# Relu inputs of four tiles ahead of the products, and a second ScalarE product in every other group

## The edit

- The relu's inputs of all four tiles come from eight matmuls of 16 columns of their own, into a free part of bank 1, ahead of the tiles' matmuls; those are 384 columns wide now, no longer 400.
- ScalarE makes one relu of 64 columns per group; the hidden values lie in two buffers.
- In odd groups ScalarE multiplies tile 2 as well as tile 3, tile 2 first. VectorE has three products in even groups and two in odd ones. The waits follow.

```diff
@@ -215,6 +215,11 @@
         turned2 = bank[1].bitcast(BF16)[:, 0:G * P].rearrange("p (j w) -> p j w", j=G)
         y = psum[:, 2 * 512:8 * 512].rearrange("p (j a w) -> p j a w", j=3, a=2)
         place = (0, 1, 0, 2)
+        hidden_p = bank[1][:, 256:256 + 16 * G]
+
+        def vector_products(cc, g):
+
+            return 5 * NG // 2 * cc + 5 * (g // 2) + 3 * (g % 2)
 
         def zrow(b, w):
 
@@ -639,43 +644,46 @@
             def step2(i, b, c, s):
                 at = behind(i, b, c, s, 1)
                 if at:
-                    relu2(at, 0)
-                    relu2(at, 1)
+                    relu2(at)
                 if behind(i, b, c, s, 0):
                     n = c * NG + s
                     act.wait_ge(sem("transposed2"), n + 1)
                     after(act, sem("column2"), G * (n - 1))
                     copy(tz_b[:, s % 2, :, 0:2, :].rearrange("p j s e -> p j (s e)"), turned01)
                     copy(tz_b[:, s % 2, :, 2, :], turned2).then_inc(sem("transposed_copied2"), 1)
-                if at:
-                    relu2(at, 2)
                 nxt = next_split(b, c, s)
                 if nxt and s % 2 == 0:
                     split_high(*nxt)
                 elif nxt:
                     split_mid(*nxt)
                 if at:
-                    relu2(at, 3)
                     _, _, cc, g = at
                     n = cc * NG + g
-                    act.wait_ge(sem("relu2"), G * n + 4)
+                    act.wait_ge(sem("relu2"), n + 1)
                     after(act, sem("summed2"), 2 * n)
+                    if g % 2:
+                        act.wait_ge(sem("column2"), G * n + 3)
+                        scale_tile(g, 2).then_inc(sem("act_wide2"), 1)
                     act.wait_ge(sem("column2"), G * n + 4)
-                    by_hidden = [t.rearrange("p a (o k) -> p a o k", k=16) for t in
-                                 (prod[:, 3].rearrange("p (a o) -> p a o", a=2), y[:, place[3], :, 0:NA])]
-                    for k in range(16):
-                        ins = act.activation(by_hidden[0][:, :, :, k], by_hidden[1][:, :, :, k], ACT.Copy,
-                                             scale=hid[:, 0, 48 + k:49 + k])
-                    ins.then_inc(sem("act_product2"), 1)
+                    scale_tile(g, 3).then_inc(sem("act_product2"), 1)
                 if s == 2 and not (isinstance(c, int) and c in (0, NCH)):
                     tanh2(1 - b, c - 1)
 
-            def relu2(at, j):
+            def scale_tile(g, j):
+
+                to, of = [t.rearrange("p a (o k) -> p a o k", k=16) for t in
+                          (prod[:, j].rearrange("p (a o) -> p a o", a=2), y[:, place[j], :, 0:NA])]
+                for k in range(16):
+                    ins = act.activation(to[:, :, :, k], of[:, :, :, k], ACT.Copy,
+                                         scale=hid[:, g % 2, 16 * j + k:16 * j + k + 1])
+                return ins
+
+            def relu2(at):
 
                 _, _, cc, g = at
-                act.wait_ge(sem("hidden2"), G * (cc * NG + g) + j + 1)
-                act.activation(hid[:, 0, 16 * j:16 * (j + 1)], y[:, place[j], 1, 3 * P:NB], ACT.Relu
-                               ).then_inc(sem("relu2"), 1)
+                act.wait_ge(sem("hidden2"), cc * NG + g + 1)
+                after(act, sem("product2"), vector_products(cc, g - 1) if g else vector_products(cc, 0) - 2)
+                act.activation(hid[:, g % 2, 0:16 * G], hidden_p, ACT.Relu).then_inc(sem("relu2"), 1)
 
             def tanh2(b, c):
 
@@ -797,12 +805,14 @@
 
                 at = behind(i, b, c, s, 1)
                 if at:
+                    hidden(at)
                     columns(at, 0)
                 if behind(i, b, c, s, 0):
                     n = c * NG + s
                     if s % 2 == 0:
                         pe.wait_ge(sem("split2"), c * NV + s // 2 + 1)
                     after(pe, sem("transposed_copied2"), n)
+                    after(pe, sem("relu2"), n)
                     for j in range(G):
                         for q in range(3):
                             to = turned01[:, j, q * P:(q + 1) * P] if q < 2 else turned2[:, j]
@@ -812,25 +822,38 @@
                 if at:
                     columns(at, 1)
 
+            def hidden(at):
+
+                _, _, cc, g = at
+                pe.wait_ge(sem("transposed_copied2"), cc * NG + g + 1)
+                for j in range(G):
+                    for q in range(2):
+                        ins = pe.matmul(hidden_p[:, 16 * j:16 * (j + 1)], tz_b[:, g % 2, j, 2],
+                                        wz[q][:, NA + NB + 3 * P:NA + 2 * NB], start=(q == 0), stop=(q == 1))
+                ins.then_inc(sem("hidden2"), 1)
+
             def columns(at, half):
 
                 _, _, cc, g = at
-                m = cc * NG + g
-                if half == 0:
-                    pe.wait_ge(sem("transposed_copied2"), m + 1)
+                m, done = cc * NG + g, vector_products(cc, g)
                 for j in range(2 * half, 2 * half + 2):
 
                     if j == 3:
                         after(pe, sem("act_product2"), m)
+                    elif j == 2:
+                        pe.wait_ge(sem("product2"), done + 1)
+                    elif j == 1:
+                        after(pe, sem("product2"), done - g % 2)
+                    elif g % 2:
+                        pe.wait_ge(sem("product2"), done)
                     else:
-                        after(pe, sem("product2"), 3 * m + (0, -1, 1)[j])
+                        after(pe, sem("act_wide2"), NG // 2 * cc + g // 2)
                     rows_ = [tz_b[:, g % 2, j, q] for q in range(3)]
                     for r in range(2):
                         for q in range(2):
-                            ins = pe.matmul(y[:, place[j], 1, 0:NB], rows_[1 + r],
-                                            wz[q][:, NA + r * NB:NA + (r + 1) * NB],
+                            ins = pe.matmul(y[:, place[j], 1, 0:NA], rows_[1 + r],
+                                            wz[q][:, NA + r * NB:NA + r * NB + 3 * P],
                                             start=(r == 0 and q == 0), stop=(r == 1 and q == 1))
-                    ins.then_inc(sem("hidden2"), 1)
                     for q in range(2):
                         ins = pe.matmul(y[:, place[j], 0, 0:NA], rows_[0], wz[q][:, 0:NA],
                                         start=(q == 0), stop=(q == 1))
@@ -1275,19 +1298,25 @@
                     dve.wait_ge(sem("q_steps2"), 2 * c + 2)
                     tt(q, q, temp[1], ALU.add).then_inc(sem("ready2"), 1)
 
-            def product(n, j):
+            def product(n, g, j):
 
                 dve.wait_ge(sem("column2"), G * n + j + 1)
-                dve.wait_ge(sem("relu2"), G * n + j + 1)
+                dve.wait_ge(sem("relu2"), n + 1)
                 tt(prod[:, j].rearrange("p (a o k) -> p a o k", a=2, k=16),
                    y[:, place[j], :, 0:NA].rearrange("p a (o k) -> p a o k", k=16),
-                   hid[:, 0, 16 * j:16 * (j + 1)].unsqueeze(1).unsqueeze(1).broadcast_to([P, 2, 24, 16]), ALU.mult
-                   ).then_inc(sem("product2"), 1)
-
-            def sum_pair(n, b, g, q):
-
-                dve.wait_ge(sem("product2"), 3 * n + 2 + q)
-                if q:
+                   hid[:, g % 2, 16 * j:16 * (j + 1)].unsqueeze(1).unsqueeze(1).broadcast_to([P, 2, 24, 16]),
+                   ALU.mult).then_inc(sem("product2"), 1)
+
+            def sum_pair(cc, b, g, q):
+
+                n, done = cc * NG + g, vector_products(cc, g)
+                if q == 0:
+                    dve.wait_ge(sem("product2"), done + 2)
+                else:
+                    if g % 2:
+                        dve.wait_ge(sem("act_wide2"), NG // 2 * cc + g // 2 + 1)
+                    else:
+                        dve.wait_ge(sem("product2"), done + 3)
                     dve.wait_ge(sem("act_product2"), n + 1)
                 dve.tensor_reduce(eo[b][:, G * g + 2 * q:G * g + 2 * q + 2, :].rearrange("p j w -> p (j w)"),
                                   prod[:, 2 * q:2 * q + 2].rearrange("p j (o k) -> p (j o) k", k=16),
@@ -1299,13 +1328,16 @@
                     _, bb, cc, g = at
                     n = cc * NG + g
                     after(dve, sem("summed2"), 2 * n - 1)
-                    product(n, 0)
-                    if not (isinstance(cc, int) and cc == 0 and g == 0):
-                        sum_pair(n - 1, bb if g else 1 - bb, (g - 1) % NG, 1)
-                    product(n, 1)
-                    after(dve, sem("summed2"), 2 * n)
-                    product(n, 2)
-                    sum_pair(n, bb, g, 0)
+                    product(n, g, 0)
+                    if g:
+                        sum_pair(cc, bb, g - 1, 1)
+                    elif not (isinstance(cc, int) and cc == 0):
+                        sum_pair(cc - 1, 1 - bb, NG - 1, 1)
```

(7 more changed lines are left out.)

## The computation

```python
h = 2.0 ** 0.5 * jax.nn.relu(emb @ W1 / 10.0 ** 0.5)
w = (h @ W2 / 16.0 ** 0.5).reshape(E, 7, MUL, MOUT)
wa_s, wb_s, wa_g, wb_g, wc, wd, we = [w[:, i] for i in range(7)]
s_out = PW_S * (jnp.einsum('eu,euw->ew', xs, wa_s) + INV_SQRT3 * jnp.einsum('eui,ei,euw->ew', xv, y1, wb_s))
...
v_out = PW_V * (INV_SQRT3 * jnp.einsum('eu,ek,euw->ewk', xs, y1, wc) + INV_SQRT3 * jnp.einsum('eui,euw->ewi', xv, wd) + jnp.einsum('eui,ea,iak,euw->ewk', xv, y2, W3J121, we))
...
return jax.ops.segment_sum(edge_ftr, edge_dst, num_segments=N)
```

## Where the time went without the edit

| what | value |
|---|---|
| median of three runs | 12,687.44 us |
| the profiled execution | 12,693.71 us |
| its span | 12,691.9 us |
| PE (matmul) busy | 3973.5 us, 31% |
| DVE (VectorE) busy | 5000.0 us, 39% |
| ACT (ScalarE) busy | 3117.6 us, 25% |
| POOL (GpSimd) busy | 9030.8 us, 71% |

### Profiler output for the unedited kernel

The page is one execution under the profiler, slowest core; times in us unless marked ns, Lnnn a source line. Parts: engine busy times, 40 slices in busy tenths (PEclk is TensorE's granted clock), DMA queues, the critical chain, the costliest instruction groups (busy, mean ns, idle before and its releaser), DMA issues.

```text
span 12691.9 us, 88183 instructions
## 1 busy us (share of the span) xinstructions
PE 3973.5 (31%) x21586; PEld 2299.5 (18%) x21586; DVE 5000.0 (39%) x9782; ACT 3117.6 (25%) x10327; POOL 9030.8 (71%) x9050
## 2 busy tenths in 40 slices
PE   2299988000000003666666666500000012000000
PEld 2155544000000002333333333300000001000000
DVE  9533322211111125999999999811010111010101
ACT  0043433000000004777777777600000000000000
POOL 6777776677777777667667667477777776777776
PEclk9966755555555557999999999855555555555555
DMA  3145533011111111111111111011111111111111
GB/s 117 24 57 65 74 52 45 17 27 30 26 29 27 26 33 23 28 29 27 25 29 29 24 29 29 15 24 28 25 28 25 28 21 25 25 28 25 28 25 26
DMA packets 933334, 411.32 MB, mean 32 GB/s; under 512 B 765754, under 2 KB 903751, under 8 KB 932670
## 3 DMA queue, kind: packets, MB, share of 16 engines
q1 hardware_dynamic: 655994, 264.32, 9.7%
q0 software_dynamic: 276928, 142.45, 8.0%
HBM read 236.20 MB, written 169.99 MB: 32 GB/s over the span
## 4 chain that ended last, share of the span: by engine, by line
POOL 53%; issue 23%; DVE 13%; PE 5%; ACT 4%; DMA 1%; DVEq 1%; ACTq 0%; POOLq 0%; SPq 0%
POOL zin L437 35%; POOL ea L437 5%; ACT prod L667 4%; POOL fetched L437 4%; DVE prod L1282 3%; DVE att L1292 3%; PE psum L830 3%; DVE fetched L1292 3%; POOL spread L442 2%; POOL dst_rows L437 2%; POOL att L437 2%; POOL qtemp L437 2%; DVE zout L1042 2%; DVE zin L1067 1%; PE psum L835 1%
## 5 line engine op out<-in xcount | busy, mean ns | idle before, releaser
L437 POOL DMA_INDIRECT zin<-table,idx x6272 | 6091.3, 971 | 2020.6 <-issue 1900.3
L830 PE MATMUL psum<-wz,tz 128*128 128x400 bf16 x6272 | 1487.8, 365 | 1134.2 <-DVE prod L1282 1132.6
L1042 DVE TENSOR_TENSOR_SCAN zout<-psum,carry,zin 128x56 f32<-128x56 f32 (+1 forms) x1792 | 409.3, 310 | 3559.1 <-DMA zin<-table,idx 3559.1
L560 ACT ACTIVATE tz<-psum 128x512 bf16<-128x512 bf16 (+4 forms) x1205 | 856.5, 757 | 2725.7 <-PE psum L853 2121.1
L753 PE MATMUL psum<-ident,carry 128*32 128x128 f32 (+1 forms) x5 | 2.0, 401 | 4152.0 <-DVE carry L1046 4152.0
L667 ACT ACTIVATE prod<-psum,hid 128x48 f32<-128x48 f32 x6272 | 1262.2, 391 | 100.7 <-PE psum L835 80.5
L1282 DVE TENSOR_TENSOR prod<-psum,hid 128x768 f32<-128x768 f32 x1176 | 1081.2, 946 | 229.9 <-ACT hid L677 196.5
L830 PEld LDWEIGHTS psum<-wz,tz 128*128 128x128 bf16 x6272 | 597.4, 104 | 1755.3 <-DVE prod L1282 1264.8
L437 POOL DMA_INDIRECT ea<-table,src_idx x728 | 688.9, 946 | 221.8 <-issue 221.8
L835 PE MATMUL psum<-wz,tz 128*128 128x384 bf16 x3136 | 834.2, 350 | 0.0
L753 PEld LDWEIGHTS psum<-ident,carry 128*32 128x32 f32 (+1 forms) x5 | 0.5, 106 | 4152.8 <-DVE carry L1046 4152.8
(11 more groups left out here) (242 smaller groups left out, 6679.6 us busy)
## 6 DMA issues: line engine op xcount, KB each, us to landing
rows<-zout SPq DMA_DIRECT2D x112, 896.0 KB, 3.8
zin<-table,idx POOLq DMA_INDIRECT x6272, 2.4
rows<-zout SPq DMA_DIRECT2D x28, 952.0 KB, 3.8
spread<-ea SPq DMA_DIRECT2D x33, 784.0 KB
zin<-in_a SPq DMA_DIRECT2D x28, 896.0 KB, 10.3
zin<-spread SPq DMA_DIRECT2D x28, 896.0 KB, 16.5
dst_rows<-spread SPq DMA_DIRECT2D x28, 896.0 KB
ea<-table,src_idx POOLq DMA_INDIRECT x728
```

What stands on the lines that cost most here:

```text
L437: return pool.indirect_dma_start(out=dst, out_offset=None, in_=src, in_offset=bass.IndirectOffsetOnAxis(ap=index, axis=0))
L560: return act.activation(dst, src, ACT.Copy)
L830: ins = pe.matmul(y[:, place[j], 1, 0:NB], rows_[1 + r], wz[q][:, NA + r * NB:NA + (r + 1) * NB], start=(r == 0 and q == 0), stop=(r == 1 ...
L1042: ins = scan(o[:, :, f], marks[:, cols(c)], src[:, :, f], carry[:, f:f + 1], op0, op1)
```

## Measured

The kernel now needs 2.0% more time.

The kernel takes 12,951.67 us (four runs, 12,930.62 to 12,954.74) against 12,689.24 us before: a ratio of 1.0204, 95% interval 1.0186 to 1.0221. It is slower by 12,951.67 - 12,689.24 = 262.4 us, or 262.4 / 196 = 1.34 us for each of the 196 pairs of groups. The loss is clear of the noise; whether it is more than 2% the interval leaves open.

The account below looks back on a forecast made before the run. VectorE set the pace before; after the change, a 17.0 us loop through ScalarE's double run, VectorE and TensorE, lengthened by VectorE's lumps to 18.0 us a pair, loses 180 us: 12,860 us, between 12,650 and 13,040.

Parts of the forecast that it names:

- VectorE sets the pace before: In the stage from about 4.9 to 8.2 ms of the kernel before, VectorE sets the pace, busy 561.68 of 600 us.
- ScalarE's order decides, not its total: ScalarE has room in total, 12.6 us per pair becoming about 15 us; the order behind its double run decides.
- The sum, 18.0 us a pair and 12,860 us: Estimate for a pair of groups against 17.07 us before: 196 pairs times 0.9 us is 180 us lost.
- a loop of 17.0 us: Double run 6.4 us, relu 0.2, VectorE's products and reduction 4.6, two tiles of 1.0, transposes 0.83, copies 1.51, split 1.48.
- VectorE's work on whole chunks: VectorE's other work, about 1.7 us per group in lumps of 2 to 5 us, lengthens some pairs to 18 to 20 us.
- 15.3 us through VectorE alone: Loop per pair through VectorE alone, about 15.3 us plus the scans or combining that lie behind the even group.
- the path: From the double run's end through relu and VectorE's three products and one reduction, 4.6 us, before TensorE may write the shared place.
- The change removes three relus and their waits: On VectorE, three small relus and their waits go, besides one product of 0.946 us in every other group.
- The forecast's strongest case against itself: ScalarE's second run and copies overlap VectorE's lumps: pair 16 us, 15 plus 1 of waits, 12,480 us; chance of faster 0.2.

## Afterwards

### Why the prediction was right, and where its steps missed

**Main cause.** The loss is ScalarE's second run of sixteen products, which adds 3.07 us to its work in every other group (6.29 us for both runs, 3.22 us for one). With that run given back to VectorE and the rest of the change kept, the kernel took 12,704.69 us against 12,704.55 us before; with the run in place it took 12,951.67 us against 12,689.24. The run costs more than its engine's idle time suggests because it stands in several chains, and the next pair of groups waits for whichever ends last. One goes through the place in PSUM that tiles 0 and 2 share: tile 2's products, then TensorE's tiles 0 and 1 of the next group, the next transposes, ScalarE's copies. The others go through ScalarE's own order: both runs, the relu, and then either the transposes and copies or VectorE's next product. With tile 2's run cut to one instruction, which shortens all of them, the kernel took 12,706.41 us: 245 of the 262 us were gone. With tile 3's run cut by as much, which leaves the first as long, it took 12,902.31 us, so 49 us were gone. With the shared place free early but fifteen other instructions put into ScalarE's order, so that only the first was shorter, it took 13,170.32 us; that kernel also started its long run later, so it shows that the length alone is enough for a loss, and not how much of the 262 us it is.

**Why taking the run away gives no gain either.** The kernel with tile 2's run cut still had half a product less per group on VectorE, and yet was no faster than the kernel before. From 5200 to 8000 us its VectorE products took 763.3 us instead of 910.7, but VectorE was busy for 2584.03 us instead of 2619.26: of 147 us taken away, 112 came back in other work. Some of it is in scans, here in the kernel before and in that one:

```profile
L1067 DVE TENSOR_TENSOR_SCAN zin<-pen,carry_in,dst_rows 128x56 f32<-128x56 f32 x736 | 196.5, 337 | 0.0
L1090 DVE TENSOR_TENSOR_SCAN zin<-pen,carry_in,dst_rows 128x56 f32<-128x56 f32 x736 | 242.2, 398 | 0.0
```

The same 736 scans took 46 us longer. The last section has what lay beside such scans; that this is the reason here was not tested.

**"VectorE sets the pace before" held.** It was busy for 562 of 600 us. The Trainium skill, "Perfetto Trace Analysis", section "Identifying the Most-Contended Engine", says to optimize the engine with the highest occupancy first. The change does that, and the trace shows what it takes besides: VectorE's products fell from three to two and a half per group, and its waits ahead of them rose from 37.6 to 91.5 us in 600. ScalarE, which took the work over, had spare time in sum (443 of 600 us busy), but not at that point of its order.

**"ScalarE's order decides, not its total" held.** Its work per pair was forecast as about 15 us and came out as 483.35 / 33 = 14.65 us. Its products went from 14.4% to 35.9% of the chain of waits between 6000 and 6600 us.

**The sum, 18.0 us a pair and 12,860 us, was near but low.** A pair took 18.18 us by the window, 18.29 us by the repeating pattern, and 1.34 us more than before by the times, where 0.9 us was forecast. The sum had two terms. The first, a loop of 17.0 us (double run, relu, VectorE's products and a sum, two tiles, transposes, copies, split), is in the trace: pairs whose chain is this loop take 16.74 us. Its relu was put at 0.2 us and took 0.34 to 0.50. The second, about 1 us on average for VectorE's work on whole chunks, with some pairs at 18 to 20 us, is there too: where that work stands in the loop, pairs take up to 20.72 us. A further figure of the forecast, 15.3 us through VectorE alone, was given without its terms, and no run isolates it.

**The step that missed is the path.** The forecast let every pair go through VectorE. In seven of 14 pairs the chain touches VectorE for less than 2 us or not at all, and these take 18.0 us on average, not 17.0. So that the average came so near is in part luck: half of the pairs reached it by a path that the sum did not have. There it runs from ScalarE's runs through the relu or TensorE's tiles straight to the transposes and the copies. The forecast had neither the wait of the transposes for the relu nor the wait of the tiles for tile 2's products. Over all pairs ScalarE waits for transposes 85.9 us in 600, or 2.6 us a pair, and two things make it. One is the new order relu, transposes, copies, forced because the relu inputs share bank 1 with the transposes; the wait is 1.09 us where nothing else is late. With the relu inputs in tile 1's bank, and the matmuls in the order that this needs, the wait fell to 5.3 us in 600 and the loss from 262 to 165 us (12,870.04 against 12,704.55 us). The other is that TensorE starts late, behind tile 2's products (97.2 us of waiting in 600), and is then slow: the forecast had 1.0 us for a tile and 0.83 us for the transposes, and at a granted clock of 0.50 they took 1.9 and 1.4 to 1.5 us. No run changed the clock alone, so its share of the loss stays open.

On the bank, the Trainium skill, "PSUM — Partial Sum Buffer", section "PSUM bank collisions raise a hardware error", says that two engines must not use one bank in the same partition at once and that the hardware does not hold one of them back, so a semaphore must. The wait on the relu in the code fits that, and the trace shows ScalarE's idle time behind it, 1.09 us at the least; no run here shows a collision.

**"The change removes three relus and their waits" was given no figure of its own; it is worth nothing in this kernel alone.** With the relu part and without the second product the kernel took 12,704.69 us against 12,704.55 us. Beside the second product it does help: with four relus per group instead of one, the second product made the kernel 13,134.13 us against 12,704.55, a loss of 430 us instead of 262.

**The way to a faster kernel did not open.** The forecast's strongest case against itself needed ScalarE's waits to fall to 1 us a pair; they were 3.53 us.

### What to carry to other kernels

Before work is moved from the busiest engine to one with spare time, follow what stands behind it in the taker's program order and what buffer it holds while it runs: a run of 3.07 us cost 1.34 us a pair although its engine had been idle for a quarter of the time. Small values that share a PSUM bank with a large transfer tie the two engines' orders together, and whether that costs anything depends on who sets the pace: nothing here with VectorE in front, about 97 us with ScalarE in front. To tell chains of like length apart, shorten each alone and then what they have in common; shortening some but not all can give little (49 of 262 us here) and looks like an acquittal. And read the chain of waits over a whole turn of the kernel's pattern: 55 us here showed no VectorE at all, where the 600 us around it did.

### What the runs showed of the hardware

VectorE's scans took longer where GpSimd's subtractions lay beside them. Rows of scans and of GpSimd's subtractions from the timeline of the kernel after:

```profile
6289.01 3.85 DVE L1090 TENSOR_TENSOR_SCAN zin<-pen,carry_in,dst_rows 128x56 f32<-128x56 f32 x8
...
6289.47 1.65 POOL L537 TENSOR_TENSOR rest<-zin,ea 128x768 f32<-128x768 f32 x1
...
6299.97 1.91 DVE L1090 TENSOR_TENSOR_SCAN zin<-pen,carry_in,dst_rows 128x56 f32<-128x56 f32 x8
...
6306.46 1.65 POOL L537 TENSOR_TENSOR rest<-zin,ea 128x768 f32<-128x768 f32 x1
...
6306.96 2.88 DVE L1090 TENSOR_TENSOR_SCAN zin<-pen,carry_in,dst_rows 128x56 f32<-128x56 f32 x8
```

The same eight scans take 1.91 us with no subtraction beside them, 2.88 us where one overlaps them for 1.15 us, and 3.85 us where a whole one of 1.65 us lies within them. The Trainium skill, "SBUF — State Buffer", section "Who interferes with whom", says that a VectorE instruction with two inputs in SBUF contends with a GpSimd instruction that reads SBUF; the trace agrees, and the growth of 0.97 and 1.94 us is of the size of the overlap, 1.15 and 1.65 us. No run here changed that alone. In 600 us the scans of this line rose from 335 to 382 ns each, 160 of them, about 7.5 us.
